# Causal attention: projections get a PSUM bank of their own, probability transposes two that ScalarE alone reads, unit products share one

## The chip, the cores and the metric

The kernel runs on one core of a Trainium2 chip. The metric is the device time of one execution in microseconds (us); the median of three runs stands for the kernel. One more execution was taken with the hardware profiler, and all rows below come from it.

## The reference, cut to what matters

Eight stages run one after the other on 32 sequences of 256 rows and 128 channels. Two of them hold causal attention with 16 heads of 8 channels: the second (called `l0t` in the traces, inside the block `l0f`) and the seventh (`l3a`).

```python
# l0t: x = x + attention(layernorm(x, ln1_w), c_attn_w, c_proj_w)
att = einsum('bhqd,bhkd->bhqk', q, k) / sqrt(hd)
att = where(causal, att, -inf)
y = einsum('bhqk,bhkd->bhqd', softmax(att), v).reshape(b, t, c) @ c_proj_w
# l3a: no output projection, a bias that falls with the distance of the key
score = einsum('bhqd,bhkd->bhqk', q, k) / scale + alibi
out = einsum('bhqk,bhkd->bhqd', softmax(causal(score)), v)
```

The other six stages are not touched.

## The kernel before, in words

One function, `causal_attn_stage`, builds both stages; `inner` is true for `l0t` (which has an output projection) and `alibi` for `l3a`. A turn handles two sequences, called lanes 0 and 1; a stage has 16 turns, the middle 14 in a loop. A turn has eight units: unit u is four heads of one sequence (units 0 to 3 of lane 0, 4 to 7 of lane 1). A half-turn is four units.

Each engine runs its own program in order, and semaphores tie them. In one step u of a turn TensorE does, in this order:

- for p = 0 and 1: the scores of two heads of unit u+1 (L1183, L1187, into the tile `pS`), then the transposes of two heads' probabilities of unit u (L1225, tag `("T", u, p)`);
- `back_to_rows` of unit u-2 (L1196): two transposes of the unit's products back to rows;
- `weigh` of unit u-1 (L1212, L1215): transposed probabilities times v;
- the third block of probability transposes, `("T", u, 2)`;
- late work for the next sequence (L1290 to L1301): projections of q, k and v (L1248, L1241), transposes of normalised rows (`rows_in`, L1233) and, in `l0t`, the output projection `y` (L1264). Its input, the transposed rows `o` (`rows_out`, L1257), stands at the head of steps 2 and 6.

VectorE takes maxima of the scores (`tops`, L1040 to L1042), reads the projections (`copy_qk` L1026 or L1028, `copy_v` L1032, `add_out` L1062) and divides the products (`outputs`, L1049, L1051). ScalarE copies the transposed probabilities (`copy_probs`, L1331), takes the exponentials (`exps`, L1325), copies the products (`copy_unit`, L1339) and the transposed rows (`copy_rows`, L1335).

PSUM has eight banks. `pS` takes four. Two banks, `pT`, are a ring: probability transposes and all the late and early work take them in turn, in the order of one list of tags, and a use waits until the use two places before has been read (`slot`). `pO[0]` holds the products of two units by channel, `pO[1]` those of two units by row.

Of the kernel before, what the change touches and what calls it, by code (L numbers as in the profile page):

```python
# [7 lines left out]
ALU = mybir.AluOpType  # L8
# [3 lines left out]
P = 128  # L12
# [857 lines left out]
def causal_attn_stage(nc, core, W, name, scale, load, n_loads, alibi, inner):  # L870
# [7 lines left out]
    with ExitStack() as ctx:  # L878
# [26 lines left out]
        by_row = [pO[1][:, k * SEQ:(k + 1) * SEQ].rearrange("p (t r d) -> p t r d", t=TILES, r=4) for k in range(2)]  # L905
        (weights_in, weights_ready, inner_xn, slot_in_psum, act_read, dve_read, scores_in_psum, top_ready, prob_ready,
         unit_in_psum, unit_copied, unit_by_row, unit_read, o_ready) = (S.sem(s) for s in (
             "weights_in", "weights_ready", "inner_xn", "slot_in_psum", "act_read", "dve_read", "scores_in_psum",
             "top_ready", "prob_ready", "unit_in_psum", "unit_copied", "unit_by_row", "unit_read", "o_ready"))
# [10 lines left out]
        BY_ACT = "Txo"  # L920

        def tiles_of_turn(first, last):
            tags = []
            for u in range(U):
                early, late = EARLY.get(u, []), LATE[u]
                if first and u == 2:
                    early, late = [], [t for t in late if t[0] != "y"]
                if last and u >= 3:
                    late = [t for t in late if t[0] == "y"]
                tags += early + [("T", u, c) for c in range(3)] + late  # L930
            if last and inner:
                tags += [("o", 2), ("y", 2)]
            return tags

        class Turn:

            def __init__(self, i, kind):
                self.i, self.kind = i, kind
                self.tags = START if kind == "start" else tiles_of_turn(kind == "first", kind == "last")
# [4 lines left out]
            def value(self, tag, of):  # L944

                k = self.count(self.tags[:self.tags.index(tag) + 1], of)
                if self.kind == "start":
                    return k
                pro = self.count(START, of)
                if self.kind == "first":  # L950
                    return pro + k
                whole, short = self.count(tiles_of_turn(False, False), of), self.count(tiles_of_turn(True, False), of)
                return self.i * whole + (pro - whole + short + k)

        def in_psum(t, tag):
            return slot_in_psum, t.value(tag, lambda x: True)
# [4 lines left out]

        def bank(t, tag):
            whole, short = len(tiles_of_turn(False, False)), len(tiles_of_turn(True, False))
            assert whole % 2 == 0 and short % 2 == 0
            return pT[(t.tags.index(tag) + (0 if t.kind == "start" else len(START))) % 2]
# [12 lines left out]
        def pair(t, u, p):  # L978
            return t.i * (2 * U) + (2 * u + p + 1)

        with nc.Block() as block:
# [7 lines left out]
            def _(eng):  # L989
# [29 lines left out]
                def copy_qk(t, what, n, b):  # L1019
# [3 lines left out]
                    src = bank(t, tag)[:, :].rearrange("p (g s) -> p g s", g=2)  # L1023
# [6 lines left out]
                def copy_v(t, n):  # L1030
                    eng.wait_ge(*in_psum(t, ("v", n)))
                    eng.tensor_copy(v[n][:, :, :, 0:HEAD],  # L1032
                                    bank(t, ("v", n))[:, 0:SEQ].rearrange("p (t h d) -> p t h d", t=TILES, h=HEADS))\
# [11 lines left out]
                def outputs(t, u):  # L1045
# [3 lines left out]
                    chain.link(eng.reciprocal(rden[u % 2][:, :, :], by_row[u % 2][:, :, :, HEAD]))  # L1049
                    dst = S.r[n][:, :, 4 * HEAD * g:4 * HEAD * (g + 1)].rearrange("p t (r d) -> p t r d", r=4)  # L1050
                    chain.link(eng.tensor_tensor(dst, by_row[u % 2][:, :, :, 0:HEAD],  # L1051
# [6 lines left out]
                def add_out(t, owner, n, tag):  # L1058
                    eng.wait_ge(*in_psum(t, tag))
                    for k in range(TILES):  # L1060
                        y = S.of(core.Y, owner, n, k)
                        ins = eng.tensor_tensor(y, y, bank(t, tag)[:, k * P:(k + 1) * P], ALU.add)  # L1062
# [8 lines left out]

                def turn(t, before):
                    more, first = t.kind != "last", t.kind == "first"
                    for u in range(U):
                        for p in range(2):
                            if u in (1, 2):
                                copy_qk(t, "qk"[u - 1], 1, p)
                            if more and u in (5, 6):
                                copy_qk(t, "qk"[u - 5], 0, p)
                            if p == 0 and u == 3:  # L1080
                                copy_v(t, 1)
                            if p == 0 and u == 7 and more:
                                copy_v(t, 0)
                            if p == 1 and u == 3 and inner and not first:
                                add_out(t, before.i, 1, ("y", 1))
                            if p == 1 and u == 7 and inner:
                                add_out(t, t.i, 0, ("y", 0))
# [67 lines left out]
            def _(eng):  # L1155
# [35 lines left out]
                def back_to_rows(t, u):  # L1191
                    eng.wait_ge(unit_copied, unit(t, u))
                    if u or t.kind != "first":
                        eng.wait_ge(unit_read, unit(t, u - 1))
                    for k in range(TILES):
                        ins = eng.transpose(pO[1][:, (u % 2) * SEQ + k * P:(u % 2) * SEQ + (k + 1) * P],  # L1196
                                            oU[u % 2][:, k * P:(k + 1) * P], core.ident[:, :])
                    ins.then_inc(unit_by_row, 1)

                def weigh(t, before, u):  # L1200

                    g, n = u % GROUPS, u // GROUPS
                    eng.wait_ge(*read(t, ("T", u, 2)))
# [4 lines left out]
                    for r in range(4):  # L1208
                        out = by_channel[u % 2][32 * r:32 * r + 32, :]
# [3 lines left out]
                    for r in range(4):  # L1213
                        out = by_channel[u % 2][32 * r:32 * r + 32, :]
# [4 lines left out]
                def transposes(t, before, u, c):  # L1219
# [3 lines left out]
                    out = slot(t, before, ("T", u, c))  # L1223
# [3 lines left out]
                    ins.then_inc(slot_in_psum, 1)  # L1227

                def rows_in(t, before, owner, n):
                    eng.wait_ge(inner_xn if inner else S.xn_ready, S.nth(owner, n))  # L1230
                    out = slot(t, before, ("x", n))
                    for k in range(TILES):
                        ins = eng.transpose(out[:, k * P:(k + 1) * P], S.xn[n][:, k, :], core.ident[:, :])  # L1233
                    ins.then_inc(slot_in_psum, 1)

                def project(t, before, n, what, x_turn):
                    eng.wait_ge(*read(x_turn, ("x", n)))
                    if what == "v":
                        out = slot(t, before, ("v", n))
                        for k in range(TILES):  # L1240
                            ins = eng.matmul(out[:, k * P:(k + 1) * P], S.xT[n][:, k * P:(k + 1) * P], wv[:, :],  # L1241
# [1829 lines left out]
```

## Time and profile before

| | |
|---|---|
| median of 3 runs | 10273.87 us (10273.75 to 10274.77) |
| the profiled execution | 10276.59 us, its span 10275.0 us |
| `l0t`, from its first transposes to its last row | 995 us, TensorE busy 873.50, VectorE 548.26, ScalarE 596.01, granted clock 0.94 |
| `l3a`, the same | 849 us, TensorE busy 791.46, VectorE 540.25, ScalarE 581.64, granted clock 1.00 |
| whole kernel | TensorE busy 82%, VectorE 66%, ScalarE 57%, GpSimd 13% |

The profiled execution takes 1.6 us more than its span, which lie outside the first and last instruction. Busy time counts overlapping instructions once; where the starts of TensorE's groups follow one another without an idle note, the difference of two starts is what the group costs.

### The profile page before, as it was taken

To read this page: it belongs to the slowest core of one execution; us is meant where nothing else is said; L and a number is where in the kernel's file an instruction comes from. 1 tells how busy PE (TensorE), PEld (TensorE's weight loads), DVE (VectorE), ACT (ScalarE), POOL (GpSimd) and SP (SyncE) were. 2 spreads that over 40 slices of the span, in tenths; PEclk is the share of its full clock that TensorE was granted. 3 is DMA by queue.
4 is the path that set the end of the run, shared out by engine and by line. 5 is a ranking of instruction groups with operands and counts; after the bars stand their busy time and mean duration, and the time that the engine had idled before them with its cause. 6 is when DMAs were issued, how large, how long until landed. Compare 5 with 4: busy or idle time off the path is not lost. (4 is left out here: it accounts for less than half of the span.)

```text
span 10275.0 us, 156658 instructions
## 1 busy us (share of the span) xinstructions
PE 8432.6 (82%) x54714; PEld 5961.3 (58%) x54714; DVE 6785.6 (66%) x13940; ACT 5830.6 (57%) x10215; POOL 1378.2 (13%) x1293
## 2 busy tenths in 40 slices
PE   6878877888887888788799995688888888779985
PEld 5666665656563444444567773466665666556654
DVE  7999996555446998999722224577755666556653
ACT  6777775556335777777534342355544555346663
POOL 0000000000120000000011111244412333110001
PEclk8988989999998989888899997799999999899997
DMA  0000000000000222111200000000000000000000
GB/s 28 0 0 0 0 0 4 0 0 0 8 0 15 78 80 78 67 67 71 104 1 0 0 0 2 6 0 0 0 3 7 0 0 0 3 7 0 0 3 16
DMA packets 54618, 167.17 MB, mean 16 GB/s; under 512 B 8074, under 2 KB 31200, under 8 KB 37728
## 3 DMA queue, kind: packets, MB, share of 16 engines
q1 hardware_dynamic: 54496, 165.56, 4.6%
q8 instruction: 74, 1.21, 0.0%
q14 instruction: 48, 0.39, 0.0%
HBM read 157.13 MB, written 8.42 MB: 16 GB/s over the span
## 5 line engine op out<-in xcount | busy, mean ns | idle before, releaser
L1917 ACT ACTIVATE l1a_bond<-l1a_bond,l1a_pos 128x512 f32<-128x512 f32 x1024 | 654.3, 712 | 263.7 <-DVE l1a_bond L1658 261.1
L820 ACT ACTIVATE l1f_hT<-l1f_pH,l1f_b 128x512 f32<-128x512 f32 x512 | 351.8, 687 | 520.0 <-PE l1f_pH L768 511.2
L1658 DVE TENSOR_TENSOR l1a_bond<-l1a_a_bond,l1a_b_bond_in 128x2048 f32<-128x2048 f32 x256 | 585.7, 2288 | 33.1 <-DVE l1a_prod L1614 18.0
L395 DVE TENSOR_TENSOR_SCAN l0a_state<-l0a_decay,l0a_drive 128x1024 f32<-128x1024 f32 x256 | 584.3, 2282 | 34.0 <-ACT l0a_decay L581 34.0
L1662 DVE TENSOR_TENSOR l1a_dmg<-l1a_a_dmg,l1a_b_dmg 128x2048 f32<-128x2048 f32 x256 | 585.0, 2285 | 0.0
L1736 PEld LDWEIGHTS l1a_p<-l1a_prod,ident 128*128 128x128 f32 x4096 | 487.5, 198 | 158.5 <-issue 79.2
L494 PE MATMUL l0a_pY<-l0a_prod,ident 128*128 128x256 f32 x2048 | 565.8, 426 | 1.1 <-DVE l0a_prod L400 1.1
L1736 PE MATMUL l1a_p<-l1a_prod,ident 128*128 128x128 f32 x4096 | 506.8, 284 | 63.2 <-DVE l1a_prod L1614 54.3
L2366 POOL TENSOR_TENSOR l2t_inv<-l2t_n,minus_half 128x16 f32<-128x16 f32 x128 | 385.8, 3014 | 1209.1 <-DVE l2t_n L2264 1208.9
L776 PEld LDWEIGHTS l1f_pY<-l1f_w,l1f_hT 128*128 128x128 f32 x4096 | 493.2, 199 | 75.4 <-issue 38.3
L575 ACT ACTIVATE l0a_dta<-l0a_dt,l0a_floor,l0a_a_neg 128x255 f32<-128x255 f32 x1024 | 528.5, 591 | 3.6 <-DVEq L352 3.6
L776 PE MATMUL l1f_pY<-l1f_w,l1f_hT 128*128 128x128 f32 x4096 | 497.9, 283 | 33.7 <-DVE l1f_r L708 33.7
L1826 PE MATMUL l1a_pBond<-l1a_bond,l1a_w_bond 128*32 128x512 f32 x2048 | 308.9, 678 | 230.3 <-ACT l1a_bond L1917 224.6
L1921 ACT ACTIVATE l1a_dmg<-l1a_dmg 128x2048 f32<-128x2048 f32 x256 | 485.8, 1898 | 0.0
L494 PEld LDWEIGHTS l0a_pY<-l0a_prod,ident 128*128 128x128 f32 x2048 | 427.2, 220 | 65.1 <-DVE l0a_prod L400 1.5
L768 PE MATMUL l1f_pH<-l1f_xT,l1f_w 128*128 128x512 f32 x1024 | 461.7, 596 | 0.0
L708 DVE SCALAR_TENSOR_TENSOR l1f_r<-l1f_pY,l1f_gates,l1f_r 128x128 f32<-128x128 f32 x512 | 144.1, 345 | 426.5 <-PE l1f_pY L776 424.1
L1331 ACT COPY l0t_probT<-l0t_pT 128x512 f32<-128x512 f32 x384 | 231.3, 603 | 314.3 <-PE l0t_pT L1225 313.2
L2471 PE MATMUL l2t_pO<-l2t_v,l2t_probT 128*128 128x65 f32 (+1 forms) x3072 | 395.9, 275 | 0.0
L2471 PEld LDWEIGHTS l2t_pO<-l2t_v,l2t_probT 128*128 128x128 f32 (+1 forms) x3072 | 378.9, 193 | 9.0
L2409 PE MATMUL l2t_pS<-l2t_kT,l2t_qT 128*128 128x128 f32 (+1 forms) x2048 | 376.0, 310 | 3.6 <-ACT l2t_kT L2587 2.9
L1325 ACT ACTIVATE l3a_prob<-l3a_pS,l3a_floor 128x128 f32<-128x128 f32 (+1 forms) x1024 | 348.2, 429 | 34.3 <-DVE l3a_floor L1042 30.5
(474 smaller groups left out, 20551.1 us busy)
## 6 DMA issues: line engine op xcount, KB each, us to landing
l1a_window<-val_rows SPq DMA_DIRECT2D x128, 1024.0 KB, 4.7
val_rows<-l1a_val SPq DMA_DIRECT2D x32, 128.0 KB, 1.9
out<-rows SPq DMA_DIRECT2D x1, 4096.0 KB, 15.9
l1f_w<-L_ffn_W SPq DMA_DIRECT2D x1, 2048.0 KB
l2t_wqkv<-L_ffn_wqkv SPq DMA_DIRECT2D x2, 768.0 KB, 4.3
l0a_w_conv<-L_attn_conv_w SPq DMA_DIRECT2D x1, 1024.0 KB, 5.2
l0a_pick<-bc_pick SPq DMA_DIRECT2D x1, 1024.0 KB, 6.9
l0f_w<-L_ffn_w SPq DMA_DIRECT2D x1, 1024.0 KB, 6.9
```

The costliest lines, as they stand in the source:

```text
L395: chain.link(eng.tensor_tensor_scan(out=state[k][:, :, :].rearrange("p g s -> p (g s)"), data0=decay[k][:, :, :].rearrange("p g s -> p (g ...
L494: ins = eng.matmul(pY[:, half, :], core.ident[:, :], prod[w % 2][:, g, :], start=(s == 0), stop=(s == STATES - 1))
L575: ins = eng.activation(dta[k][:, g, 1:SEQ], dt[n][:, half, 1:SEQ], ACT.Relu, bias=floor[:, 0:1], scale=a_neg[:, half, first + g:first + g ...
L768: eng.matmul(pH[k % 4][:, :], w1[:, e, c * P:(c + 1) * P], S.xT[0][:, :], start=True, stop=True).then_inc(h_in_psum, 1)
L776: ins = eng.matmul(pY[e % 2][:, t * P:(t + 1) * P], hT[e % 2][:, c, t * P:(t + 1) * P], w2[:, e * FC + c, :], start=(c == 0), stop=(c == F ...
L1658: eng.tensor_tensor(bond[b % RING][:, :, :, :], windows_of(a_bond, b), b_bond_in[:, half, :, :].unsqueeze(1).to_broadcast([P, BATCH, SEQS, ...
L1662: eng.tensor_tensor(dmg[b % RING][:, :, :, :], windows_of(a_dmg, b), b_dmg[:, half, :, :].unsqueeze(1).to_broadcast([P, BATCH, SEQS, SEQ]) ...
L1736: ins = eng.matmul(p4[:, t * P:(t + 1) * P], core.ident[:, :], prod[k][:, j, :], start=(k == 0 and j == 0), stop=(k == 1 and j == RUN - 1))
L1917: ins = eng.activation(bond[b % RING][:, j, :, :], bond[b % RING][:, j, :, :], ACT.Gelu, bias=pos[:, k:k + 1])
L1921: eng.activation(dmg[b % RING][:], dmg[b % RING][:], ACT.Gelu).then_inc(dmg_act, 1)
L2366: eng.tensor_tensor(inv[t][:, :], n2[t][:, :], core.minus_half[:, 0:2 * H], ALU.pow).then_inc(inv_ready, 1)
L2471: ins = eng.matmul(pO[:, g, hh * (D + 1):(hh + 1) * (D + 1)], probT[u % 2][0:hi - lo, b, r * P:(r + 1) * P], v[n][0:hi - lo, kb, 4 * g + h ...
```

## The change

- `pT`'s two banks now hold probability transposes alone. Block number 3u+c takes bank (3u+c) mod 2, and waits for ScalarE's copy of the block two before (`probT_ready`).
- A new bank, `pL`, takes all lane work: the rows in, q, k, v, the rows out, and the output projection. It is one buffer: each use waits until the use before it has been read (`lane_free`).
- The table `LANE` gives each lane use a place (u, 0) or (u, 1) of the step. At most one use stands in a place: a pair such as q's two halves, which ran back to back at the end of a step, is now split over the two places. (u, 0) lies after `back_to_rows`, (u, 1) at the end of the step.
- `back_to_rows` of unit u-2 moves up, from after the second probability block to after the first.
- `pO[0]` and `pO[1]` become one bank with one buffer by channel and one by row; the wait for VectorE's `outputs` of the unit before (`unit_read`) moves from `back_to_rows` to `weigh`.
- VectorE reads lane use (u-1, 1) first in step u, takes the maxima of p = 0, divides the products of unit u-2 (before: after the maxima of p = 1), reads lane use (u, 0), and takes the maxima of p = 1.
- ScalarE copies the rows `o` in steps 3 and 7 (before: 2 and 6).
- The lead-in of each stage, which ran over the two banks of `pT`, runs over `pL`.

The number of matrix instructions, copies and reductions is as before.

```diff
-        pO = [S.ps(f"pO{k}", [P, 512]) for k in range(2)]
-        by_channel = [pO[0][:, k * SEQ:(k + 1) * SEQ] for k in range(2)]
-        by_row = [pO[1][:, k * SEQ:(k + 1) * SEQ].rearrange(...) for k in range(2)]
+        pL = S.ps("pL", [P, 512])
+        pO = S.ps("pO", [P, 512])
+        by_channel = pO[:, 0:SEQ]
+        rows_bank = pO[:, SEQ:2 * SEQ]
+        by_row = rows_bank.rearrange("p (t r d) -> p t r d", t=TILES, r=4)
...
-        EARLY = {2: [("o", 1)], 6: [("o", 0)]} if inner else {}
-        LATE = {0: [("q", 1, 0), ("q", 1, 1)], 1: [("k", 1, 0), ("k", 1, 1)], 2: [("v", 1)], 3: [("x", 0)],
-                4: [("q", 0, 0), ("q", 0, 1)], 5: [("k", 0, 0), ("k", 0, 1)], 6: [("v", 0)], 7: [("x", 1)]}
+        LANE = {(0, 0): ("q", 1, 0), (0, 1): ("q", 1, 1), (1, 0): ("k", 1, 0), (1, 1): ("k", 1, 1), (2, 0): ("v", 1),
+                (3, 1): ("x", 0), (4, 0): ("q", 0, 0), (4, 1): ("q", 0, 1), (5, 0): ("k", 0, 0), (5, 1): ("k", 0, 1),
+                (6, 0): ("v", 0), (7, 1): ("x", 1)}
         if inner:
-            LATE[2].append(("y", 1))
-            LATE[6].append(("y", 0))
+            LANE.update({(2, 1): ("o", 1), (3, 0): ("y", 1), (6, 1): ("o", 0), (7, 0): ("y", 0)})
...
                     for u in range(U):
+                        if u:
+                            read_lane(t, before, (u - 1, 1))
                         for p in range(2):
-                            if u in (1, 2):
-                                copy_qk(t, "qk"[u - 1], 1, p)
...
                             if u + 1 < U:
                                 tops(t, u + 1, p)
                             elif more:
                                 tops(Turn(t.i + 1, "mid"), 0, p)
-                        if u >= 2:
-                            outputs(t, u - 2)
-                        elif not first:
-                            outputs(before, U - 2 + u)
+                            if p == 0:
+                                if u >= 2:
+                                    outputs(t, u - 2)
+                                elif not first:
+                                    outputs(before, U - 2 + u)
+                                read_lane(t, before, (u, 0))
...
-                def slot(t, before, tag):
+                def lane_free(t, before, tag):
                     j = t.tags.index(tag)
-                    if j >= 2:
-                        eng.wait_ge(*read(t, t.tags[j - 2]))
+                    if j:
+                        eng.wait_ge(*read(t, t.tags[j - 1]))
                     elif before is not None:
-                        eng.wait_ge(*read(before, before.tags[j - 2]))
-                    return bank(t, tag)
+                        eng.wait_ge(*read(before, before.tags[-1]))
...
                 def back_to_rows(t, u):
                     eng.wait_ge(unit_copied, unit(t, u))
-                    if u or t.kind != "first":
-                        eng.wait_ge(unit_read, unit(t, u - 1))
...
                 def weigh(t, before, u):
-                    eng.wait_ge(*read(t, ("T", u, 2)))
+                    eng.wait_ge(probT_ready, third(t, u, 2))
+                    if u or t.kind != "first":
+                        eng.wait_ge(unit_read, unit(t, u - 1))
...
                     eng.wait_ge(prob_ready, pair(t, u, min(c, 1)))
-                    out = slot(t, before, ("T", u, c))
+                    k = 3 * u + c
+                    if k >= 2 or t.kind != "first":
+                        eng.wait_ge(probT_ready, third(t, u, c - 2))
+                    out = pT[k % 2]
...
                     for u in range(U):
-                        if inner and u == 2 and not first:
-                            rows_out(t, before, before, 1, ("o", 1))
-                        if inner and u == 6:
-                            rows_out(t, before, t, 0, ("o", 0))
                         for p in range(2):
...
                             transposes(t, before, u, p)
-                        if u >= 2:
-                            back_to_rows(t, u - 2)
-                        elif not first:
-                            back_to_rows(before, U - 2 + u)
+                            if p == 0:
+                                if u >= 2:
+                                    back_to_rows(t, u - 2)
+                                elif not first:
+                                    back_to_rows(before, U - 2 + u)
+                                lane_step(t, before, (u, 0))
                         if u:
                             weigh(t, before, u - 1)
                         elif not first:
                             weigh(before, None, U - 1)
                         transposes(t, before, u, 2)
-                        if u < 3:
-                            project(t, before, 1, "qkv"[u], before)
...
+                        lane_step(t, before, (u, 1))
...
-                        if inner and u == 2 and not first:
+                        if inner and u == 3 and not first:
                             copy_rows(t, ("o", 1), oT[1])
-                        if inner and u == 6:
+                        if inner and u == 7:
                             copy_rows(t, ("o", 0), oT[0])
```

## Rows read from the trace of the kernel before

**Rows 1.** Waits in `l0t`, 1660 to 2510 us: us in total, times, longest us.

```profile
PE l0t_pT L1225 <- DVE l0t_kT L1028: 52.4, 27, 1.9
```

**Rows 2.** Windows, `l0t`, step 2 or 6, then its half-turn: length, busy times, clock.

```profile
2023.50:2033.73 10.23, 8.06 (x65) 5.40 (x63) 4.47 (x12) 5.01 (x13) 0.00 (x0) 0.83 0.00 0
...
2023.50:2054.24 30.74, 27.15 (x246) 18.43 (x245) 17.25 (x53) 18.63 (x50) 1.80 (x4) 0.94 0.00 0
```

**Rows 3.** Timeline of TensorE in that step: start, duration, idle before in brackets.

```profile
2024.67 0.40 PE L1187 MATMUL l0t_pS<-l0t_mask,l0t_ident 128*128 128x128 bf16 x4
2027.01 0.66 PE L1225 MATMUL l0t_pT<-ident,l0t_prob 128*128 128x128 f32 x4 [1.94 <-DVE l0t_kT L1028]
...
2028.85 1.06 PE L1225 MATMUL l0t_pT<-ident,l0t_prob 128*128 128x128 f32 x4
```

**Rows 4.** Windows: an `l3a` half-turn; in it a v step, an x step.

```profile
9408.74:9434.95 26.21, 24.69 (x240) 16.73 (x239) 16.90 (x51) 18.12 (x49) 1.79 (x4) 1.00 0.00 0
...
9416.33:9422.15 5.82, 5.51 (x59) 3.85 (x58) 4.00 (x12) 3.85 (x11) 0.00 (x0) 1.00 0.00 0
9422.15:9427.22 5.07, 5.07 (x58) 3.53 (x57) 3.54 (x11) 3.76 (x11) 0.00 (x0) 1.00 0.00 0
```

**Rows 5.** Timeline of TensorE in `l3a`, a k step (step 1 or 5).

```profile
9411.23 0.40 PE L1187 MATMUL l3a_pS<-l3a_mask,l3a_ident 128*128 128x128 bf16 x4
9411.94 0.65 PE L1225 MATMUL l3a_pT<-ident,l3a_prob 128*128 128x128 f32 x4 [0.32 <-DVE l3a_qT L1026]
...
9413.53 0.66 PE L1225 MATMUL l3a_pT<-ident,l3a_prob 128*128 128x128 f32 x4
9414.02 1.03 PE L1248 MATMUL l3a_pT<-l3a_xT,l3a_wk 128*128 128x256 f32 x4
9415.27 1.13 PE L1248 MATMUL l3a_pT<-l3a_xT,l3a_wk 128*128 128x256 f32 x4 [0.22 <-ACT l3a_probT L1331]
9416.33 0.92 PE L1183 MATMUL l3a_pS<-l3a_kT,l3a_qT 32*128 32x128 f32 x8
```

**Rows 6.** Timeline of TensorE in the last turn of `l3a`: a step without lane work.

```profile
9951.19 0.92 PE L1183 MATMUL l3a_pS<-l3a_kT,l3a_qT 32*128 32x128 f32 x8
9952.05 0.40 PE L1187 MATMUL l3a_pS<-l3a_mask,l3a_ident 128*128 128x128 bf16 x4
9952.28 0.61 PE L1225 MATMUL l3a_pT<-ident,l3a_prob 128*128 128x128 f32 x4
...
9953.91 0.61 PE L1225 MATMUL l3a_pT<-ident,l3a_prob 128*128 128x128 f32 x4
9954.35 0.38 PE L1196 MATMUL l3a_pO<-ident,l3a_oU 128*128 128x128 f32 x2
9954.66 0.64 PE L1212 MATMUL l3a_pO<-l3a_probT,l3a_v 128*32 128x256 f32 x8
...
9955.45 0.66 PE L1225 MATMUL l3a_pT<-ident,l3a_prob 128*128 128x128 f32 x4
9956.04 0.92 PE L1183 MATMUL l3a_pS<-l3a_kT,l3a_qT 32*128 32x128 f32 x8
```

**Rows 7.** Timeline of `l3a`, all engines, from the p = 1 scores of an x step.

```profile
9423.78 0.92 PE L1183 MATMUL l3a_pS<-l3a_kT,l3a_qT 32*128 32x128 f32 x8
...
9426.13 0.17 DVE L1042 TENSOR_SCALAR l3a_floor<-l3a_highest 128x4 f32<-128x4 f32 x1
...
9426.47 0.23 DVE L1051 TENSOR_TENSOR l3a_r<-l3a_pO,l3a_rden 128x64 f32<-128x64 f32 x1
...
9427.62 0.43 ACT L1339 COPY l3a_oU<-l3a_pO 128x256 f32<-128x256 f32 x1
...
9428.35 0.46 ACT L1335 COPY l3a_xT<-l3a_pT 128x256 f32<-128x256 f32 x1
```

**Rows 8.** Timeline of TensorE, the lead-in of `l0t`.

```profile
1602.74 1.97 PE L1248 MATMUL l0t_pT<-l0t_xT,l0t_wk 128*128 128x256 f32 x8 [0.70 <-DVE l0t_qT L1028]
```

**Rows 9.** Groups in `l0t`: busy us, mean ns of one, idle before.

```profile
L1028 DVE COPY l0t_qT<-l0t_pT 128x512 f32<-128x512 f32 x55 | 38.0, 692 | 6.7 <-PE l0t_pT L1248 6.7
```

More of the change, by code:

```diff
@@ L922, in tiles_of_turn, with uses_of_turn @@
-        def tiles_of_turn(first, last):
+        BY_ACT = "xo"
+        def uses_of_turn(first, last):
             tags = []
[L924 to L933, printed above, removed]
+            for at in sorted(LANE):
+                tag = LANE[at]
+                if first and tag in (("o", 1), ("y", 1)):
+                    continue
+                if last and at >= (3, 1) and tag not in (("o", 0), ("y", 0)):
+                    continue
+                tags.append(tag)
+            return tags + ([("o", 2), ("y", 2)] if last and inner else [])
@@ L938, in __init__ @@
                 self.i, self.kind = i, kind
-                self.tags = START if kind == "start" else tiles_of_turn(kind == "first", kind == "last")
+                self.tags = START if kind == "start" else uses_of_turn(kind == "first", kind == "last")
             def count(self, tags, of):
@@ L960, in read @@
             return (act_read if act else dve_read), t.value(tag, lambda x: (x[0] in BY_ACT) == act)
[L962 to L965, printed above, removed]
         START_TURN = Turn(0, "start")
@@ L1070, in finish, with read_lane @@
                         S.back_residual(eng, chain, owner, n, S.r[n])
+                def read_lane(t, before, at):
+                    tag = LANE.get(at)
+                    if tag is None or tag not in t.tags:
+                        return
+                    if tag[0] in "qk":
+                        copy_qk(t, *tag)
+                    elif tag[0] == "v":
+                        copy_v(t, tag[1])
+                    elif tag[0] == "y":
+                        add_out(t, t.i if tag[1] == 0 else before.i, tag[1], tag)
                 def turn(t, before):
@@ L1234, in rows_in, with project @@
-                    ins.then_inc(slot_in_psum, 1)
-                def project(t, before, n, what, x_turn):
+                        ins = eng.transpose(pL[:, k * P:(k + 1) * P], S.xn[n][:, k, :], core.ident[:, :])
+                    ins.then_inc(lane_in_psum, 1)
+                def project(t, before, x_turn, what, n, b=None):
                     eng.wait_ge(*read(x_turn, ("x", n)))
                     if what == "v":
-                        out = slot(t, before, ("v", n))
+                        lane_free(t, before, ("v", n))
@@ L1253, in rows_out @@
+                        for h in range(2):
+                            ins = eng.matmul(pL[:, h * SEQ:(h + 1) * SEQ], (wq if what == "q" else wk)[:, 2 * b + h, :],
+                                             S.xT[n][:, :], start=True, stop=True)
+                    ins.then_inc(lane_in_psum, 1)
                 def rows_out(t, before, owner, n, tag):
                     eng.wait_ge(o_ready, S.nth(owner.i, n))
-                    out = slot(t, before, tag)
+                    lane_free(t, before, tag)
@@ L1263, in project_out, with lane_step @@
                     for k in range(TILES):
-                        ins = eng.matmul(out[:, k * P:(k + 1) * P], oT[n][:, k * P:(k + 1) * P], wo[:, :],
+                        ins = eng.matmul(pL[:, k * P:(k + 1) * P], oT[n][:, k * P:(k + 1) * P], wo[:, :],
                                          start=True, stop=True)
-                    ins.then_inc(slot_in_psum, 1)
+                    ins.then_inc(lane_in_psum, 1)
+                def lane_step(t, before, at):
+                    tag = LANE.get(at)
+                    if tag is None or tag not in t.tags:
+                        return
+                    what, n = tag[0], tag[1]
+                    if what in "qkv":
+                        project(t, before, before if n else t, *tag)
+                    elif what == "x":
+                        rows_in(t, before, t.i + 1, n)
+                    elif what == "o":
+                        rows_out(t, before, before if n else t, n, tag)
+                    else:
+                        project_out(t, before, n, tag)
@@ L1347, in turn @@
                             copy_rows(t, ("x", 0), S.xT[0])
-                        if inner and u == 2 and not first:
+                        if inner and u == 3 and not first:
                             copy_rows(t, ("o", 1), oT[1])
-                        if inner and u == 6:
+                        if inner and u == 7:
                             copy_rows(t, ("o", 0), oT[0])
```

87 lines of the change are left out of this document (31 added, 56 removed).

## Prediction

> **What bounds the kernel now.** The page comes first. Its chain of waits follows only the last stage, which the change leaves alone, so it says nothing here; the two attention stages have to be read by themselves. The table of windows by stage shows TensorE busy most of the time in both and the other engines well below, and the granted clock at 0.94 in `l0t` against 1.00 in `l3a`. So TensorE's queue sets the pace, and what can be won is the time in which it waits. The table of waits then names who ends its waits in `l0t`: VectorE's copy of k before a probability transpose, 27 times with up to 1.9 us each [rows 1]. That is a wait for a bank of the ring `pT`, not for data.
>
> The timeline shows where they stand. In step 2 or 6 of `l0t` the transposes of p = 0 start 2.34 us after the mask group [rows 3]; where nothing waits it is 0.23 [rows 6]. The cause is the order of the ring: `o` at the head of the step shifts the ring by one, so ("T", u, 0) needs k's second half read, and VectorE reads that only after the maxima of scores that TensorE has just issued. After this wait the same four transposes take 1.06 us instead of 0.66 [rows 3], and the window of that step has a granted clock of 0.83 [rows 2]: part of the step ran at the lower level, 1.2 GHz. In `l3a` no such long wait is there, but each q and k step has a short one at p = 1 (0.71 us from the mask to the transposes) and one between the two halves of the projection [rows 5].
>
> A step without lane work in the last turn of `l3a` runs at 4.85 us from scores to scores, with no idle note on TensorE [rows 6]. It is the measure of a clean step, and it also shows that ScalarE and VectorE can sustain this pace.
>
> **The change part by part.** Times are for half-turns; there are 32 of them in each stage. (0.2% is about what a measurement of this kernel can tell from no change.)
>
> *Clean half-turn, new order.* The matrix instructions are the same. In the new order the transposes of p = 0 are followed by `back_to_rows` after 0.44 us, and this by the next group after 0.31 [rows 6]. Scores and mask take 1.09 [rows 6], weigh 0.79 and the third transposes 0.59 [rows 6]. The transposes of p = 1 before weigh are a sequence that the rows do not show; it lies between 0.44 and 0.59. The step is 1.09 + 0.44 + 0.31 + 1.09 + (0.44 to 0.59) + 0.79 + 0.59 = 4.75 to 4.90. I take 4.85, as it is now. A half of a projection costs 1.06 from its start to the scores behind it [rows 5]; at the end of a step 0.10 of that comes back, since transposes take 0.49 before a projection [rows 5] and 0.59 before scores [rows 6]. So a q or k pair is 2.02. The x rows cost 5.07 - 4.85 = 0.22 [rows 4, 6], and v 5.82 - 4.85 - 0.48 = 0.49, the 0.48 being the wait 0.71 - 0.23 that this step has too [rows 4 to 6]. `l3a`: 4 x 4.85 + 2 x 2.02 + 0.49 + 0.22 = 24.15. `l0t` adds `y`, as many instructions as v, and `o`, as many as x: 24.86.
>
> *What is removed.* Against 26.21 [rows 4] that is 2.06 us per half-turn in `l3a`, and against 30.74 [rows 2] it is 5.88 in `l0t`. In the latter the long wait has 2.34 - 0.23 = 2.11 [rows 3]; its step takes 10.23 [rows 2] where 4.85 + 0.49 + 0.49 + 0.22 = 6.05 would be clean, so some 2 us more of that step go with the lower clock and a small wait before `y`. These go too if the clock follows the wait: `l3a`, with waits of a third of a microsecond, holds 1.00 throughout [rows 4]. Probability transposes will wait only for ScalarE's copy two blocks back. The block two back lies at least a weigh or a group of scores earlier, so ScalarE has done it.
>
> *What is added: waits for lane reads.* The lane bank is one buffer, and some of its readers are now close. From the start of the p = 1 scores, ScalarE ends the copy of products at 9427.62 + 0.43 - 9423.78 = 4.27 us, and the copy of x at 5.03 [rows 7]. In the new step, without lane work at (u, 0), the p = 1 scores start at 1.09 + 0.44 + 0.31 = 1.84. So x, whose step is 5.07 long, is read at 1.84 + 5.03 - 5.07 = 1.80 of the next step, where q's first half stands at 1.84. There is no slack left for the hand-over. Also VectorE now divides the products before the maxima of p = 1: floor ends at 2.52 after its scores and the division 0.40 later [rows 7], near 2.92, where these maxima start about 3.1. With the chained waits between its links they come 0.1 to 0.2 late, and all of ScalarE's tail with them. `o` and `y` in `l0t` have the same pattern. And `back_to_rows`, moved up, stands at 1.53; after a v step its copy ends at 1.84 + 0.49 + 4.27 - 5.34 = 1.26, which just holds. I price the new waits at 0.35 per half-turn in `l3a` and, with two such places, 0.65 in `l0t`. The bounds are 0 and about 1.0 and 1.7 (each place waiting half a microsecond or more, twice what the ring waits show). Behind a waiting projection stand the p = 1 scores, and VectorE and ScalarE wait for those; the other reads are far: q's second half is read by VectorE, 0.69 [rows 9], first in the next step, 1.84 before k needs the bank.
>
> *One bank for unit products.* Weigh now waits for the division of the unit before. Counted as above, that ends at 2.92 and a short step needs it at 1.84 + 1.09 + 0.44 = 3.37 or later: nothing, by 0.4 us of cover from the scores and transposes of p = 1. If the cover goes, this is rival 2. By the Trainium skill (PSUM — Partial Sum Buffer, section "PSUM bank collisions raise a hardware error") the chip does not hold one engine back while another uses the same bank and quadrant, so that sharing a bank must be paid for with semaphore waits. The trace of before has a bank for each kind of product and no wait of weigh for the division in its list, so no run here shows that price yet; by the rule the sum loses what rival 2 costs, by the rows nothing.
>
> *Lead-in.* Now q, q, k, k, v and x go through one bank in series: four reads of 0.69 [rows 9] and a smaller one, about 3.2 us, of which 0.70 is waited already [rows 8]. With hand-overs, and groups that run longer at the lower clock while waiting, I take 4 us a stage, 8 in all (6 to 10). Semaphores and instruction counts elsewhere are as before: nothing.
>
> *Sum.* The first turn of `l0t` has no `o` and `y` in its first half, and the last turns lose their late lane work; I count 31 half-turns in `l3a`, and 30 in `l0t` and 1.5 us for another. `l3a`: 31 x (2.06 - 0.35) = 53. `l0t`: 30 x (5.88 - 0.65) + 1.5 = 158. Less 8: 203 us. The profiled execution took 10276.6, so 10073.6; the median of the runs stands 2.7 lower: **10071 us**, 2.0% faster.
>
> **The rivals.**
>
> 1. *The waits move into the lane bank.* For it: the slack of 0.04 us above, twice per half-turn in `l0t`. Against it: the other twelve of sixteen uses have more than a microsecond. At the bounds of 1.0 and 1.7: 31 x 1.06 + 30 x 4.18 + 1.5 - 10 = 150, so 10124.
> 2. *The products' one bank closes a loop*: weigh, copy, back to rows, division, weigh. It decides once the division comes more than 0.4 us later than counted, for instance if VectorE is still reading k when the scores of p = 0 end. At half a microsecond in each of the four short steps of a turn, 16 turns, two stages: 64 us off the gain, 10135.
> 3. *The lower clock stays* in `l0t` although the wait is gone. For it: only that the fall and the wait stand in the same step. Against it: `l3a` at 1.00. It would keep about 1.8 us in 30 half-turns, 54: 10125.
> 4. *Slower.* VectorE reads lane use (u, 0) ahead of the maxima of p = 1, in order. If that read and the division both fall behind the end of the p = 1 scores, exponentials are late, and the next step's scores wait for them. From the p = 1 scores the exponentials end near 4.0, just before or while the copy of products starts [rows 7]; the next ones start 4.85 later, a slack of 0.85. To lose the whole 2.06 + 5.88 over eight steps, this chain must be late by 0.85 + 1.0 in every one; read and division together are 0.69 + 0.65, and TensorE issues the lane group before the scores. From there on each further 0.1 us in every step costs 256 x 0.1 = 26 us; half a microsecond beyond that point gives 10400.
> 5. *No change*, because the ring was not what TensorE waited for. The table of waits names the bank's readers, so there is little for it: 10274.
>
> **How the numbers follow.** Forecast 0.78, rival 1 0.08, rival 2 0.04, rival 3 0.04, rival 4 0.04, rival 5 0.02. The range: without new waits, with 4.75 for a step (0.1 x 4 more per half-turn at half weight, 2.26 and 6.08) and a lead-in of 6, it is 31 x 2.26 + 30 x 6.08 + 1.5 - 6 = 248, so 10026. Upward it reaches towards rivals 1 to 3: 10115. Faster by over 0.2% take the forecast and rivals 1 to 3, 0.94; same 0.02; slower 0.04.
>
> **What would show it.** The waits of a probability transpose for k, q and `l0f_rows` are gone from `l0t`, the clock of all its steps is 1.00, and half-turns take near 25.5 and 24.5 us. New entries: projections waiting for ScalarE's copy of x, `y` for that of `o`, at some tenths of a microsecond. Weigh has no wait for VectorE. The prediction fails if a wait over half a microsecond stands in every step, if the clock falls elsewhere, or if a clean step is no longer 4.85.

## The result, and the profile after

The changed kernel takes **10011.4 us** (median of 4 runs, 10008.03 to 10024.14); the kernel before took 10274.32 us beside it (4 runs, 10273.75 to 10278.77). The ratio is 0.9746, with a 95% interval of 0.9733 to 0.9759: 2.5% faster. The forecast was 10071, 2.0% faster, with 10026 as its lower end. The direction was as forecast; the time lies 15 us below the range.

The profiled execution took 10024.14 us, the slowest of the four, against 10276.59 before. Measure each attention stage from the start of the load of its q weights to the first load of the next stage. `l0t` went from 1005.4 to 819.0 us and `l3a` from 861.6 to 792.7: 186.4 + 68.9 = 255.3 us. The rest of the span, with the same code in both kernels, took 8408.0 us before (10275.0 less the two stages) and 8410.9 after (10022.6 less the two), so the two profiled executions differ by 252.4. Over all profiled executions of this study that rest varies from 8397.5 to 8410.9 us, and the profiled execution after is the slowest of its four; a difference of 263 between the medians fits this.

Windows of the changed kernel (length; busy time of TensorE, its weight loads, VectorE, ScalarE, GpSimd; granted clock): a half-turn of `l0t`, one of `l3a`, and the two whole stages.

```profile
2001.56:2026.10 24.54, 24.54 (x246) 17.32 (x245) 17.34 (x54) 19.09 (x51) 1.81 (x4) 1.00 0.00 0
9195.93:9219.62 23.69, 23.69 (x241) 16.57 (x239) 17.08 (x52) 18.72 (x50) 1.79 (x4) 1.00 0.00 0
...
1597.00:2405.00 808.00, 796.04 (x7808) 559.08 (x7808) 549.85 (x1682) 610.69 (x1600) 56.12 (x124) 0.98 0.00 0
...
8947.00:9728.50 781.50, 768.48 (x7616) 535.59 (x7616) 544.33 (x1627) 599.96 (x1569) 56.51 (x126) 0.98 0.00 0
```

The half-turn of `l0t` was 30.74 us at a clock of 0.94 [rows 2] and is 24.54 at 1.00; that of `l3a` was 26.21 [rows 4] and is 23.69. TensorE is busy for the whole of both windows. Its busy time in the stage fell as well, from 873.50 in `l0t` to 796.04, with the same number of instructions. Most of that is time at the lower clock which is gone, but not all: in `l3a`, whose clock was 1.00 before, busy time fell too, from 791.46 to 768.48.

The waits of TensorE (PE) and of its weight loads (PEld) in the middle of `l0t` (1660 to 2330 us) and of `l3a` (9010 to 9660 us), all but the lines marked "issue" and those of `pS` and `pO`: us in total, times, longest us.

```profile
PEld l0t_pT L1229 <- ACT l0t_probT L1334: 21.4, 108, 0.2
...
PEld l0t_pL L1250 <- ACT l0t_xT L1338: 4.7, 27, 0.4
PEld l0t_pL L1265 <- ACT l0t_oT L1338: 4.3, 28, 0.2
...
PE l0t_pL L1250 <- ACT l0t_xT L1338: 0.2, 1, 0.2
...
PEld l3a_pT L1229 <- ACT l3a_probT L1334: 16.3, 82, 0.2
...
PEld l3a_pL L1250 <- ACT l3a_xT L1338: 4.3, 28, 0.2
```

The wait for k, 52.4 us in total and up to 1.9 each [rows 1], is gone, and so are those for q and `l0f_rows` that the prediction named. What is new stands where the forecast put it, at the projections behind a copy of x and at `y` behind a copy of `o`; it is 0.2 us on average (4.7 us in 27 times, 4.3 in 28) and never more than 0.4.

The timeline of TensorE in the changed `l0t`, step 2 or 6, which answers to [rows 3], and in `l3a` a q and a k step, which answer to [rows 5]:

```profile
2006.18 0.40 PE L1188 MATMUL l0t_pS<-l0t_mask,l0t_ident 128*128 128x128 bf16 x4
2006.41 0.61 PE L1229 MATMUL l0t_pT<-ident,l0t_prob 128*128 128x128 f32 x4
2006.85 0.38 PE L1195 MATMUL l0t_pO<-ident,l0t_oU 128*128 128x128 f32 x2
2007.19 0.68 PE L1265 MATMUL l0t_pL<-l0t_wo,l0t_oT 128*128 128x128 f32 x4
2007.80 0.92 PE L1184 MATMUL l0t_pS<-l0t_kT,l0t_qT 32*128 32x128 f32 x8
...
9204.53 0.92 PE L1184 MATMUL l3a_pS<-l3a_kT,l3a_qT 32*128 32x128 f32 x8
...
9206.07 0.38 PE L1195 MATMUL l3a_pO<-ident,l3a_oU 128*128 128x128 f32 x2
9206.39 1.10 PE L1250 MATMUL l3a_pL<-l3a_xT,l3a_wq 128*128 128x256 f32 x4
9207.43 0.92 PE L1184 MATMUL l3a_pS<-l3a_kT,l3a_qT 32*128 32x128 f32 x8
...
9212.82 0.38 PE L1195 MATMUL l3a_pO<-ident,l3a_oU 128*128 128x128 f32 x2
9213.04 1.03 PE L1250 MATMUL l3a_pL<-l3a_xT,l3a_wk 128*128 128x256 f32 x4
9214.00 0.92 PE L1184 MATMUL l3a_pS<-l3a_kT,l3a_qT 32*128 32x128 f32 x8
...
9216.42 0.66 PE L1229 MATMUL l3a_pT<-ident,l3a_prob 128*128 128x128 f32 x4
9216.91 1.03 PE L1250 MATMUL l3a_pL<-l3a_xT,l3a_wk 128*128 128x256 f32 x4
9217.87 0.92 PE L1184 MATMUL l3a_pS<-l3a_kT,l3a_qT 32*128 32x128 f32 x8
```

From the mask to the transposes of p = 0 it is 0.23 us, where it was 2.34. The two projections of k show the clean prices: 0.22 from `back_to_rows` to the projection (9212.82 to 9213.04) and 0.96 from the projection to the scores (9213.04 to 9214.00, and again 9216.91 to 9217.87). The projection of q waits for the copy of x and shows the price of that: 0.32 and 1.04, so 0.10 + 0.08 = 0.18 more.

One part went worse than forecast, the lead-in. Timeline of TensorE at the start of the changed `l0t` (idle before in brackets), then windows from the first transposes of x to the first transposes of probabilities: `l0t` and `l3a` of the changed kernel, then the same two of the kernel before:

```profile
1598.34 2.05 PE L1250 MATMUL l0t_pL<-l0t_xT,l0t_wq 128*128 128x256 f32 x4 [0.55 <-ACT l0t_xT L1338]
1602.61 2.04 PE L1250 MATMUL l0t_pL<-l0t_xT,l0t_wq 128*128 128x256 f32 x4 [2.22 <-DVE l0t_qT L1026]
1605.53 2.04 PE L1250 MATMUL l0t_pL<-l0t_xT,l0t_wk 128*128 128x256 f32 x4 [0.88 <-DVE l0t_qT L1026]
1608.45 2.04 PE L1250 MATMUL l0t_pL<-l0t_xT,l0t_wk 128*128 128x256 f32 x4 [0.88 <-DVE l0t_kT L1026]
1611.37 1.19 PE L1245 MATMUL l0t_pL<-l0t_wv,l0t_xT 128*128 128x128 f32 x4 [0.88 <-DVE l0t_kT L1026]
```
```profile
1597.13:1620.64 23.51, 16.91 (x60) 10.04 (x61) 8.17 (x25) 3.00 (x10) 1.81 (x4) 0.50 0.00 0
8947.19:8969.36 22.17, 16.92 (x60) 10.05 (x61) 6.68 (x17) 4.28 (x11) 0.89 (x2) 0.50 0.00 1
...
1597.26:1610.97 13.71, 10.83 (x60) 7.20 (x61) 8.03 (x25) 2.87 (x10) 1.80 (x4) 0.84 0.00 0
9127.76:9140.38 12.62, 10.27 (x61) 7.05 (x61) 6.54 (x17) 4.16 (x11) 0.89 (x2) 0.85 0.01 2
```

The kernel before took 13.71 us at a clock of 0.84 and 12.62 at 0.85. With one bank TensorE waits before every projection, the granted clock stays at 0.50, which is the level of 1.2 GHz, and every projection takes twice its later time. The loss is 9.80 + 9.55 = 19.4 us.

### The profile page after: what moved, and what is told of

Same layout as the page of the kernel before. It is cut to its first block and busy times, and to the rows that moved or that the text cites. A ratio compares the mean times of both kernels' runs of the same rounds, so it can differ in the third digit from the quotient of the medians.

```text
span 10022.6 us, 156584 instructions
## 1 busy us (share of the span) xinstructions
PE 8334.8 (83%) x54698; PEld 5932.9 (59%) x54714; DVE 6792.8 (68%) x13940; ACT 5868.8 (59%) x10215; POOL 1379.8 (14%) x1293
## 5 line engine op out<-in xcount | busy, mean ns | idle before, releaser
L1328 ACT ACTIVATE l0t_prob<-l0t_pS,l0t_floor 128x128 f32<-128x128 f32 (+1 forms) x1024 | 347.3, 422 | 78.2 <-DVE l0t_floor L1040 78.1
```

The source lines that it names most:

```text
L1328: ins = eng.activation(prob[u % 2][:, r, lo:hi], pS[:, r, lo:hi], ACT.Exp, bias=floor[u % 2][:, a, r:r + 1], scale=scale)
```

## The experiments

The theory after the result: a middle half-turn is now paced by TensorE's instructions alone; what was won is the ring's wait, and in `l0t` the lower clock that came with it; the lead-in pays for the one bank; and the two halves of a projection must be apart and the division early for the rest to hold. The rivals are named with each experiment. All edits are made to the changed kernel, "after" below.

**1. Lead-in over three banks.** Before the first probability transposes the two banks of `pT` are free, so the lead-in takes `pL`, `pT[0]`, `pT[1]` in turn. Everything else is as after.

```diff
+        def lane(t, tag):
+            return (pL, pT[0], pT[1])[t.tags.index(tag) % 3] if t.kind == "start" else pL
...
-                    if j:
+                    if t.kind == "start":
+                        if j >= 3:
+                            eng.wait_ge(*read(t, t.tags[j - 3]))
+                    elif j:
```

> The changed kernel, but the lead-in of each stage takes the lane bank and the two probability banks in turn. Theory (serial use of one bank made the lead-in wait, and the waits kept the clock at its lower level): from the first transposes to the first probability transposes the lead-in goes back from 23.5 and 22.2 us to 13 to 15 in l0t and l3a, and the whole time falls by 12 to 20 us, to about 9995. Rival (the lead-in is slow because TensorE was idle before it, whatever the banks): only the waits of 0.9 to 2.2 us go, the clock stays low, and the gain is 4 to 8 us. Half-turns stay at 24.54 and 23.69 in both.

9997.49 us (median of 4, 9995.61 to 10004.27), ratio to before 0.973 (0.9714 to 0.9747). `l0t` lost 10.6 us against after and `l3a` 6.3. The timeline of TensorE at the start of `l0t`, then windows of this kernel's lead-ins as above and of the 8 us behind that of `l3a`:

```profile
1596.35 3.78 PE L1256 MATMUL l0t_pT<-l0t_xT,l0t_wq 128*128 128x256 f32 x8 [0.46 <-ACT l0t_xT L1344]
1599.93 1.23 PE L1256 MATMUL l0t_pL<-l0t_xT,l0t_wk 128*128 128x256 f32 x4
1600.99 1.03 PE L1256 MATMUL l0t_pT<-l0t_xT,l0t_wk 128*128 128x256 f32 x4
1601.86 0.61 PE L1251 MATMUL l0t_pT<-l0t_wv,l0t_xT 128*128 128x128 f32 x4
```
```profile
1595.23:1608.43 13.20, 11.09 (x61) 7.91 (x62) 7.94 (x25) 3.23 (x10) 1.80 (x4) 0.76 0.00 0
8927.93:8941.01 13.08, 10.97 (x60) 7.88 (x61) 6.54 (x17) 4.51 (x11) 0.89 (x2) 0.76 0.01 2
8941.01:8949.00 7.99, 7.99 (x34) 5.90 (x32) 3.72 (x11) 4.05 (x11) 0.89 (x2) 0.50 0.00 0
```

The four projections run one after the other. The first two take 3.58 us from start to start of the next group and are at the low level; the third takes 1.06 and the fourth 0.87, so the clock rose by the third. The idle time before the lead-in is the same in both kernels (15.99 us in after, 15.70 here), which rules out the rival. So the serial waits held the clock down, and the loss in the lead-in was theirs. Not all of it came back in `l3a`: there the clock stood at 0.50 for 8 us behind the lead-in, where after had 0.88 in such a stretch, and 2.8 of the 9.1 us went again. In both stages of this kernel scores wait 1.52 us for exponentials just before that stretch; in `l0t` the clock is 0.87 over the 8 us behind it. Why it came back later in `l3a` was not settled. The same kernel was timed once more beside experiment 5 and took 9997.13 us (9991.04 to 10003.1):

> The kernel with the lead-in over three banks once more, beside the one that reads x and o early: as the first time, near 9997 in both theories, so that the difference of the two is read on one chip.

**2. The halves of a pair together again.** Both halves of q and k stand at the end of the step, through the one bank.

```diff
-        LANE = {(0, 0): ("q", 1, 0), (0, 1): ("q", 1, 1), (1, 0): ("k", 1, 0), (1, 1): ("k", 1, 1), (2, 0): ("v", 1),
+        LANE = {(0, 1): ("q", 1, 0), (0, 2): ("q", 1, 1), (1, 1): ("k", 1, 0), (1, 2): ("k", 1, 1), (2, 0): ("v", 1),
...
                             read_lane(t, before, (u - 1, 1))
+                            read_lane(t, before, (u - 1, 2))
...
                         lane_step(t, before, (u, 1))
+                        lane_step(t, before, (u, 2))
```

> The changed kernel, but the two halves of q and of k stand back to back at the end of their step again, in the one lane bank. Theory (the bank of its own pays only because the pairs are split over two places): the second half waits for VectorE's copy of the first, 0.69 us and hand-overs, about 0.9 us in each of two steps of a half-turn; half-turns 26.3 in l0t and 25.5 in l3a, the whole 100 to 120 us longer than the changed kernel. Rival (one bank is enough as soon as probabilities are out of the way): half-turns within 0.3 us of 24.54 and 23.69.

One execution, 10142.94 us; the two stages are 63.2 and 61.1 us longer than after. The timeline of TensorE in a k step of `l0t`, and the window of a half-turn:

```profile
2002.75 1.03 PE L1251 MATMUL l0t_pL<-l0t_xT,l0t_wk 128*128 128x256 f32 x4
2004.64 1.13 PE L1251 MATMUL l0t_pL<-l0t_xT,l0t_wk 128*128 128x256 f32 x4 [0.86 <-DVE l0t_kT L1026]
2005.70 0.49 PE L1185 MATMUL l0t_pS<-l0t_kT,l0t_qT 32*128 32x128 f32 x4
```
```profile
2001.47:2028.00 26.53, 24.89 (x245) 17.34 (x245) 17.23 (x54) 18.86 (x52) 1.81 (x4) 1.00 0.00 0
```

The second half waits 0.86 us, and then takes 1.06 to the scores instead of 0.96. Two such places are 2 us of a half-turn, 32 of them 64 us: that is the whole of it. With one lane bank the split of the pairs is needed. The 1.06 is also the figure that the prediction took for a clean projection.

**3. A wait put back, with and without more of it.** In steps 2 and 6 of `l0t` the transposes of p = 0 wait again: in the first kernel until VectorE has the maxima of p = 0, in the second until it has also made a copy that nobody reads (512 columns from one SBUF tile to another). This is the old wait without the old ring.

```diff
+                            if inner and p == 0 and u in (2, 6):
+                                eng.wait_ge(top_ready, pair(t, u + 1, 0))
                             transposes(t, before, u, p)
```
```diff
+                            if inner and p == 0 and u in (2, 6):
+                                eng.tensor_copy(idle_copy[:, :, :], ...).then_inc(idle_done, 1)
...
+                            if inner and p == 0 and u in (2, 6):
+                                eng.wait_ge(idle_done, t.i * 2 + (u // 4 + 1))
                             transposes(t, before, u, p)
```

> The changed kernel, with a wait put back in steps 2 and 6 of l0t: the first probability transposes wait for the maxima of the scores just issued, about 1.4 us. Theory A (in the kernel before, the clock fell because of the wait): if 1.4 us is enough, the step's clock falls below 0.9 and the half-turn is 24.54 + 1.4 + 1.7 = 27.6, 94 us on the whole; if it takes more, 25.9 and 44 us with the clock at 1.00. Theory B (the clock fell for another reason): 25.9 and the clock at 1.00. l3a unchanged at 23.69 in both.

> As the run with the wait for maxima, but VectorE does one more copy of 128x512 from and to SBUF before it lets TensorE go, so that the wait is about 1.8 to 2.1 us, as long as the one in the kernel before. Theory A (the wait itself lowers the clock): the step's clock falls to about 0.83, and the half-turn is near 28.3, 110 to 120 us on the whole. Theory B (the clock fell for another reason than the wait): the clock stays 1.00 and the half-turn is near 26.6, 60 us on the whole.

One execution of each: 10076.99 and 10148.47 us; `l0t` alone is 66.4 and 124.9 us longer than after, and `l3a`, which was not touched, is within 0.2 us. The timeline of TensorE at the wait in the first and in the second kernel:

```profile
2027.50 0.65 PE L1229 MATMUL l0t_pT<-ident,l0t_prob 128*128 128x128 f32 x4 [1.40 <-DVE l0t_floor L1040]
```
```profile
2007.17 0.65 PE L1233 MATMUL l0t_pT<-ident,l0t_prob 128*128 128x128 f32 x4 [1.72 <-DVE l0t_idle_copy L1095]
```

Four windows in a row of the second kernel, each of half the mean half-turn, so that every second one holds a wait:

```profile
1704.00:1718.00 14.00, 13.97 (x143) 9.67 (x144) 9.54 (x28) 10.44 (x28) 0.89 (x2) 1.00 0.01 2
1718.00:1732.00 14.00, 12.28 (x92) 8.56 (x92) 7.00 (x24) 7.11 (x20) 0.91 (x2) 0.76 0.00 1
1732.00:1746.00 14.00, 13.99 (x138) 9.67 (x136) 9.24 (x28) 10.82 (x29) 0.89 (x2) 1.00 0.00 0
1746.00:1760.00 14.00, 12.28 (x128) 8.65 (x130) 9.66 (x33) 9.44 (x26) 0.92 (x2) 1.00 0.00 0
```

In the first kernel a half-turn at full clock is 26.17 us, 1.63 over after, and 32 x 1.63 = 52 of the 66 us are the wait alone; the clock fell in 6 or 7 of 32 half-turns. In the second, from the mask to the transposes it is 2.12 us instead of 0.23, and 32 x 1.89 = 60 of the 125 us are the wait; the rest goes with the clock. The windows show two waits (12.28 us busy of 14), one with the clock at 0.76 and 92 matrix instructions, one at 1.00 and 128. Such windows from 1676 to 2348 us hold 24 waits; the clock falls in the window of 16 of them or in the next, and every third wait (1746, 1830, 1914 and so on) leaves it at 1.00. So theory B falls in both kernels: a wait of this length does bring the clock down, as the prediction assumed, but not each time, and what decides a single case is not in these rows.

**4. The division late.** VectorE divides after the maxima of p = 1, as it did before the change, while the products now have one bank with one buffer by row.

```diff
                             if p == 0:
-                                if u >= 2:
-                                    outputs(t, u - 2)
-                                elif not first:
-                                    outputs(before, U - 2 + u)
                                 read_lane(t, before, (u, 0))
+                        if u >= 2:
+                            outputs(t, u - 2)
+                        elif not first:
+                            outputs(before, U - 2 + u)
```

> The changed kernel, but VectorE divides the products of unit u-2 after the maxima of p = 1 again, as in the kernel before; TensorE's order and the one bank stay. Theory (the shared bank is free only because the division was moved ahead of those maxima): weigh waits for the division; from the p = 1 scores the maxima end at 2.5 us and the division at about 3.1, while weigh stands at 1.53, so 1.5 us in each of 256 steps, 390 us and more if the clock falls with it: 10400 or above, slower than the kernel before. Rival (the division has slack in either place): within 20 us of the changed kernel.

One execution, 10491.05 us, slower than the kernel before; `l0t` is 211 us longer than after and `l3a` 268. The timeline of TensorE in a step of `l0t`, and its waits from 1660 to 2600 us:

```profile
2005.13 0.61 PE L1229 MATMUL l0t_pT<-ident,l0t_prob 128*128 128x128 f32 x4
2007.17 0.91 PE L1213 MATMUL l0t_pO<-l0t_probT,l0t_v 128*32 128x256 f32 x8 [1.44 <-DVEq L1052]
```
```profile
PE l0t_pO L1213 <- DVEq L1052: 147.7, 104, 1.4
PE l0t_pO L1213 <- ACT l0t_probT L1334: 21.9, 16, 1.4
```

DVEq L1052 is VectorE's signal behind its division. Weigh waits 1.4 us in nearly every step: 120 waits in 940 of the 1030 us of a stage with 128 steps. Over 128 steps that is about 180 us; the rest of the 211 and 268 goes with a lower clock, 0.96 from 1660 to 2600 us and 0.90 in `l3a` from 9200 to 10100. Weigh stands behind the p = 1 scores and transposes, so it cannot start until VectorE has taken the maxima of those scores and then divided. The shared bank costs nothing only because the division was moved ahead of them.

**5. The best version: rows read at once.** Experiment 1 still waits behind the copies of x and `o`. Here x and `o` are transposed at place (u, 0) and ScalarE copies them in the same step, behind the exponentials of p = 0; v and `y` go to (u, 1). In the turn that follows, VectorE adds lane 0's `y` first.

```diff
-        LANE = {..., (2, 0): ("v", 1), (3, 1): ("x", 0), ..., (6, 0): ("v", 0), (7, 1): ("x", 1)}
+        LANE = {..., (2, 1): ("v", 1), (3, 0): ("x", 0), ..., (6, 1): ("v", 0), (7, 0): ("x", 1)}
         if inner:
-            LANE.update({(2, 1): ("o", 1), (3, 0): ("y", 1), (6, 1): ("o", 0), (7, 0): ("y", 0)})
+            LANE.update({(2, 0): ("o", 1), (3, 1): ("y", 1), (6, 0): ("o", 0), (7, 1): ("y", 0)})
...
                         for p in range(2):
+                            if p and more and u == 3:
+                                copy_rows(t, ("x", 0), S.xT[0])
...
+                            if p and inner and u == 6:
+                                copy_rows(t, ("o", 0), oT[0])
                             copy_probs(t, u, p)
```

> The lead-in of three banks, and the rows x and o put into the first place of their steps (v and y into the second), so that ScalarE copies them between the exponentials of p = 0 and the second probability block of the same step. Theory (the tenths that TensorE still waits are ScalarE's copies of x and o at the head of the next step): 0.18 us per half-turn of l3a and 0.37 of l0t go, 32 x 0.55 = 17 us against the kernel with the lead-in alone, about 9980; the q step falls from 6.76 to 6.58, as the k step. Rival (the copy only moves ScalarE's delay to the exponentials of p = 1 and the scores behind them): no gain or a loss of up to 20 us.

**9979.72 us** (median of 4, 9977.68 to 9989.68), ratio to before 0.9718 (0.9701 to 0.9734). Against experiment 1 in the same set of runs `l0t` lost 10.6 us and `l3a` 5.2. In the middle of either stage no matrix instruction of TensorE is listed with a wait, and its weight loads wait for another engine 0.2 us at most (for copies of probabilities). The window of a half-turn of `l0t`, and the starts of two projections of v in a row in `l3a`:

```profile
2001.29:2025.46 24.17, 24.17 (x246) 17.25 (x245) 17.28 (x54) 18.75 (x51) 1.80 (x4) 1.00 0.00 0
```
```profile
9181.57 0.61 PE L1255 MATMUL l3a_pL<-l3a_wv,l3a_xT 128*128 128x128 f32 x4
9205.08 0.61 PE L1255 MATMUL l3a_pL<-l3a_wv,l3a_xT 128*128 128x128 f32 x4
```

The half-turns are 24.17 and 23.51 us. This is the clean half-turn of the prediction, measured.

## Why the prediction was right in kind and wrong in size

| | predicted us | measured us |
|---|---|---|
| half-turns of `l0t` | 158 | 186.4 + 9.8 = 196.2 |
| half-turns of `l3a` | 53 | 68.9 + 9.6 = 78.5 |
| lead-ins | -8 | -19.4 |
| sum | 203 | 255.3 |

The measured half-turns are what the stage gained plus what its lead-in lost.

**Clean half-turn: the step that failed.** The prediction has a half of a projection at "1.06 from its start to the scores behind it". That group of [rows 5] had just waited 0.22 us; a group that has not waited costs 0.96, and the place behind `back_to_rows` costs 0.22 where 0.31 was taken from [rows 6], the value in front of weigh. So the first half of a pair is 0.22 + 0.96 - 0.31 = 0.87, the second 0.49 + 0.96 - 0.59 = 0.86, and the pair 1.73 instead of 2.02. Two pairs and 0.04 on v make 0.62. Experiment 5 has 23.51 in `l3a` and 24.17 in `l0t`, against 24.15 and 24.86: 0.64 and 0.69 less. A step of 4.85 and 0.22 for x held: the x step of the changed `l3a` takes 5.06 (9199.47 to 9204.53).

**Waits for lane reads.** The place and the releaser were right; the price was half. It is 23.69 - 23.51 = 0.18 per half-turn in `l3a` and 24.54 - 24.17 = 0.37 in `l0t`, where 0.35 and 0.65 were taken. Rival 1 falls. The two terms together are 0.81 x 31 = 25 us in `l3a`, all of its difference, and 0.97 x 30 = 29 us of 38 in `l0t`. Most of the 9 left there is in the half-turn of before that was taken as the sample. The projections of v in `l0t` start at 1604.72, 1630.51 and so on to 2558.19 before, and at 1611.37, 1633.95 and so on to 2369.79 after, 32 of them in both. The first stretch between two of them gained 25.79 - 22.58 = 3.2 us, where the prediction has 1.5 for a half-turn that differs; the thirty others took 30.92 on average before and 24.53 after, a gain of 6.39 where the half-turn shown gained 6.20. That is 1.7 + 5.7 us; under 2 us remain.

**What is removed.** The wait of 2.11 is gone to the last hundredth (2.34 to 0.23), and the clock follows it: 1.00 in the middle half-turns. Rival 3 falls. Experiment 3 shows the link from the other side: a wait of 1.72 us put back costs about as much again in clock, 124.9 us in all. That is near the 196.2 - 78.5 = 118 us by which the half-turns of `l0t` gained more than those of `l3a`, which had no such wait. Of the 2.52 us that a half-turn of `l3a` gained, 26.21 - 24.69 = 1.52 was idle time of TensorE [rows 4] and 1.00 busy time. No run puts back the ring alone, or `back_to_rows` at its old place alone, so the 2.52 are not divided among these parts of the change.

**One bank for unit products.** The count was right: the division ended at 2008.23 in the changed `l0t`, 2.91 after the scores of p = 0 at 2005.32, where 2.92 was predicted, and weigh has no wait for VectorE in either stage. Rival 2 needs the division late, and experiment 4 shows what it then costs: 1.4 us a step, not the half a microsecond in every second step that the rival was priced at. Experiment 4 and the changed kernel differ in the order of VectorE's queue alone, and the wait of weigh costs nothing in the one and, with the clock, 211 and 268 us a stage in the other. By the Trainium skill (PSUM — Partial Sum Buffer, section "PSUM bank collisions raise a hardware error") the accesses of two engines to one bank have to be kept apart by semaphores. These two traces show what that wait costs here.

**Lead-in.** The direction was right and the size too small: 19.4 where 8 was taken from 6 to 10. The prediction counted 2.5 us of new waits for reads a stage and left 1.5 for hand-overs and the lower clock. TensorE's idle time in the two lead-ins grew by 3.7 and 2.9 us, about as counted; its busy time grew by 6.1 and 6.6, because the clock, 0.84 and 0.85 before, stood at 0.50 from end to end. Experiment 1 gave 16.9 us of it back.

**Rivals 4 and 5** fall with the result.

The range missed mainly for the price of a projection. Its lower end took the new waits at zero and 0.4 us off the step at half weight, but kept 1.06 for the projection, as the only row at hand; the row's own idle note said that it was no clean one. With 0.64 and 0.69 in place of those 0.2 the lower end would have been 248 + 31 x 0.44 + 30 x 0.49 = 276 us, near 10000, and would have held the result. The errors did not all point one way: the lead-in lost 11 us more than forecast, and that hid as much of the gain that the half-turns made beyond the forecast.

## What to carry to other kernels

Keep the buffers that TensorE needs in every step apart from those that a slower reader empties: here the ring in which the readers of two engines alternated made probability transposes wait up to 1.9 us for VectorE's copy of k. When buffers are merged, move the read ahead of the slow work in the reader's queue and the two writers apart, and check both: each of these cost 120 us or more when undone here. Take clean prices from groups without an idle note on themselves or on what precedes them, and look at a lead-in apart from the loop, where banks that the loop needs are still free.

## What the runs showed of the hardware

- The granted clock stayed at 0.50 through 22.17 and 23.51 us in which TensorE is busy for 16.9 us, with waits of 0.55 to 2.22 us between its groups (the lead-ins of the changed kernel). In experiment 1, where four projections ran without a wait between them, it had risen by the third (1.06 us, after 3.58 for the first two).
- A wait of 1.4 us in every half-turn of `l0t` lowered the clock in 6 or 7 of 32 half-turns, one of 1.72 us at 16 of 24 waits (experiment 3). Whether a given wait does so was not settled.
- Half a projection of q or k that has just waited takes 1.04 to 1.06 us to the next group (after, experiment 2), one without a wait 0.96.
